# A transformer layer on one core: head buffers prepared during the projection, FFN weights turned in the last head group, query loads moved one group ahead

**Profile.** How to read it: one execution, slowest core, us unless ns; L and a number is a source line. 1 busy time by engine, 2 the same in 40 slices (tenths; PEclk the granted TensorE clock), 3 DMA queues, 4 the chain that set the end, 5 groups by cost and what they waited for, 6 DMA issues and landing times. The chain is left out here.

```text
span 1437.9 us, 34913 instructions
## 1 busy us (share of the span) xinstructions
PE 1284.3 (89%) x11332; PEld 1077.6 (75%) x11332; DVE 1035.3 (72%) x2081; ACT 752.7 (52%) x1134; POOL 603.8 (42%) x704
## 2 busy tenths in 40 slices
PE   6988915999999998999999994799999999999997
PEld 5877814777777777777777763689999999999986
DVE  4874554656666666666666642699999999999996
ACT  3333300555555555555555553466666666666664
POOL 0130052222112222112222200698888888888885
PEclk9999965999999999999999997799999999999999
DMA  7999966787777778777778713322222222222200
GB/s 237 314 314 282 327 137 91 97 120 118 105 105 112 106 114 116 104 109 109 108 112 119 104 33 102 75 64 61 75 62 72 63 71 65 68 67 67 67 31 30
DMA packets 182649, 162.87 MB, mean 113 GB/s; under 512 B 86668, under 2 KB 154892, under 8 KB 176396
## 3 DMA queue, kind: packets, MB, share of 16 engines
q1 hardware_dynamic: 182600, 162.24, 55.2%
HBM read 90.18 MB, written 61.54 MB: 106 GB/s over the span
## 5 line engine op out<-in xcount | busy, mean ns | idle before, releaser
L783 ACT ACTIVATE at_prob<-at_exp_ps 128x1024 f32<-128x1024 f32 x320 | 310.6, 1022 | 290.6 <-PE at_exp_ps L628 290.6
L816 DVE TENSOR_REDUCE at_mx<-at_max_ps 128x2 f32<-128x384 f32 x480 | 249.7, 553 | 189.5 <-PE at_max_ps L613 189.3
L586 POOL CAST at_qs<-at_q_in 64x2048 fp32r<-64x2048 f32 x64 | 121.2, 1894 | 490.7 <-DMA at_q_in<-parts 469.3
L613 PE MATMUL at_max_ps<-at_ks,at_qs 128*128 128x192 f32 (+1 forms) x992 | 184.9, 297 | 86.6 <-POOL at_qs L586 43.3
L613 PEld LDWEIGHTS at_max_ps<-at_ks,at_qs 128*128 128x128 f32 x992 | 154.6, 200 | 136.1 <-issue 105.6
L628 PE MATMUL at_exp_ps<-at_qs,at_ks 128*128 128x128 f32 (+2 forms) x1056 | 212.0, 340 | 0.5 <-DMA at_qs<-at_m_lo 0.5
L645 PE MATMUL at_o_ps<-at_prob,at_vals 128*17 128x64 f32 (+3 forms) x4608 | 201.0, 287 | 0.0
L628 PEld LDWEIGHTS at_exp_ps<-at_qs,at_ks 128*128 128x128 f32 x1056 | 154.4, 195 | 14.6 <-ACT at_prob L783 1.6
L645 PEld LDWEIGHTS at_o_ps<-at_prob,at_vals 128*17 128x17 f32 x4608 | 123.3, 98 | 47.9 <-issue 20.1
L1096 PE MATMUL fi_gu_ps<-fi_wgu_hi,fi_ax_hi 128*128 128x512 f32 (+1 forms) x384 | 145.2, 378 | 1.8 <-DVE fi_h L1279 1.8
L1097 PE MATMUL fi_gu_ps<-fi_wgu_hi,fi_ax_lo 128*128 128x512 f32 (+1 forms) x384 | 145.0, 378 | 0.0
(11 more groups left out here) (150 smaller groups left out, 2751.4 us busy)
## 6 DMA issues: line engine op xcount, KB each, us to landing
at_q_in<-parts SPq DMA_DIRECT2D x192, 128.0 KB, 4.6
at_ks<-parts SPq DMA_DIRECT2D x192, 128.0 KB, 7.7
parts<-pr_part_hi SPq DMA_DIRECT2D x32, 512.0 KB, 4.5
parts<-pr_part_lo SPq DMA_DIRECT2D x32, 512.0 KB, 6.3
v_scr<-pr_v_out SPq DMA_DIRECT2D x32, 272.0 KB, 7.2
at_vals<-v_scr SPq DMA_DIRECT2D x64, 136.0 KB, 7.4
fi_x_kept<-fi_x SPq DMA_DIRECT2D x64, 136.0 KB, 2.0
pr_x_in<-in_L_attn_x_dram SPq DMA_DIRECT2D x16, 512.0 KB, 7.1
```

The source lines that it names most:

```text
L586: pool.tensor_copy(qs[buf][rows, :, j], q_in[buf][rows].rearrange("p (b i) -> p b i", i=BLK)).then_inc(q_spread, 1)
L613: last = pe.matmul(out[:, i * WIN:i * WIN + n], q[:, qb].rearrange("p j i -> p (j i)"), k[:, qb * BLK:qb * BLK + n], start=True, stop=True)
L783: act.activation(prob[:, u], exp_ps[u % 2][:], ACT.Exp, scale=SCALE).then_inc(exp_done, 1)
L816: dve.tensor_reduce(mx[buf][:, 2 * w + 1:2 * w + 3], max_ps[v % 2][:, 0:2 * WIN].rearrange("p (i k) -> p i k", i=2), AX.X, ALU.max).then_i ...
```

**Starting point.**

| what | before |
|---|---|
| device time, median of 3 | 1430.97 us |
| the profiled execution's own time | 1439.81 us |
| its span | 1437.9 us |
| TensorE (PE) busy | 1284.3 us, 89% |
| VectorE (DVE) busy | 1035.3 us, 72% |
| ScalarE (ACT) busy | 752.7 us, 52% |
| GpSimd (POOL) busy | 603.8 us, 42% |
| query loads `at_q_in`, 128 KB each, x192 | 4.6 us from issue to landing |
| key loads `at_ks`, 128 KB each, x192 | 7.7 us from issue to landing |
| value loads `at_vals`, 136 KB each, x64 | 7.4 us from issue to landing |

**Task.**

```python
q, k, v = (x @ Wq + bq), (x @ Wk + bk), (x @ Wv + bv)       # split into 16 heads of 16
out0 = softmax(q_block0 @ k_all.T * scale) @ v_all           # the first block sees every token
outw = softmax(q_block_i @ k_{i, i-1, i+1}.T * scale) @ v    # the others see three blocks
x = layernorm(x + (concat(out0, outw) @ Wo + bo))
# fp4_quant_dequant rounds blocks of 16 values to the FP4 grid with one scale per block
gate, y = fp4_linear(x, w_gate), fp4_linear(x, w_up)         # 256 -> 704
x = layernorm(x + fp4_linear(silu(gate) * y, w_down))        # 704 -> 256
```

**Patch.** Buffers 0 and 1 and their semaphores now exist from the projection on (`Heads`). GpSimd zeroes and marks buffer 0 at the start of the projection and buffer 1 after the weights are rounded; the marker rows are written by GpSimd instead of by DMA. SyncE loads groups 0 and 1 at projection tiles 9 and 13, and GpSimd spreads their queries there. Buffer 2 is zeroed and marked at the start of `attend`. In the steady loop the queries of group g+3 are loaded after the values of g+2, where those of g+2 were loaded ahead of its keys. The last group loads the quantised FFN weights and transposes them in the slots where the next group's maxima would stand; `finish` loses its weight block.

```diff
+def preset_buffer(pool, heads, i):
+    q, qs, k, vals, done = heads.q_in[i], heads.qs[i], heads.ks[i], heads.vals[i], heads.preset[i]
+    by_four = lambda a: a.rearrange("p (b f i) -> p b f i", f=MARKS, i=BLK)
+    def mark(a, base, fill):
+        return pool.affine_select(out=by_four(a), in_=by_four(a), compare_op=ALU.not_equal, fill=fill, base=base,
+                                  pattern=[[0, NBLK // MARKS], [1, MARKS], [0, BLK]], channel_multiplier=-1)
+    pool.memset(q[:], 0.0).then_inc(done, 1)
+    pool.wait_ge(done, 1)
+    pool.memset(vals[:], 0.0).then_inc(done, 1)
+    pool.wait_ge(done, 2)
+    pool.memset(k[:].bitcast(F32), 0.0).then_inc(done, 1)
+    pool.wait_ge(done, 3)
+    pool.memset(qs[:].bitcast(F32), 0.0).then_inc(done, 1)
+    for j in range(GH):
+        first, at = 4 + 7 * j, j * HROWS + M_AT
+        rows = q[at:at + EXTRA]
+        pool.wait_ge(done, first)
+        mark(rows, 0, UNSEEN).then_inc(done, 1)
+        pool.wait_ge(done, first + 1)
+        mark(rows, MARKS, UNSEEN).then_inc(done, 1)
+        pool.wait_ge(done, first + 2)
+        pool.tensor_copy(k[at:at + EXTRA, BLK:BLK + N], rows).then_inc(done, 1)
+        pool.wait_ge(done, first + 3)
+        pool.memset(k[at:at + 2, BLK:BLK + N].bitcast(F32), 1.0).then_inc(done, 1)
+        pool.wait_ge(done, first + 4)
+        pool.memset(rows, 0.0).then_inc(done, 1)
+        pool.wait_ge(done, first + 5)
+        mark(rows, 2, 1.0).then_inc(done, 1)
+        pool.wait_ge(done, first + 6)
+        pool.memset(q[at:at + EXTRA, 0:BLK], 0.0).then_inc(done, 1)
+    pool.wait_ge(done, BUF_PRESETS)
...
 # project, SyncE
+        LOAD_AT = (9, 13)
+                if (t := at(0)) and isinstance(t.n, int) and t.n in LOAD_AT:
+                    load_group(LOAD_AT.index(t.n))
+            def load_group(g):
+                for i in range(2):
+                    sp.wait_ge(stored[i], 16 * STORES * PER // 2)
+                sp.wait_ge(heads.preset[g], BUF_PRESETS)
+                load_queries(sp, heads, parts, g, g)
+                load_keys(sp, heads, parts, g, g)
+                load_values(sp, heads, v_scr, g, g)
...
 # project, GpSimd
+            preset_buffer(pool, heads, 0)
+            for w in range(3):
+                round_weight(w)
+            preset_buffer(pool, heads, 1)
+            for g in range(EARLY_BUFS):
+                spread_queries(pool, heads, g, g, 0)
...
 # attend, SyncE
-            for g in range(2):
-                load_q(g, g)
-                load_k(g, g)
-                mark(g)
-                load_v(g, g)
-            sp.wait_ge(buf_zeroed[2], ZEROED)
-            mark(2)
+            load_q(2, 2)
             maxima(0, 0)
-            def body(g, buf, loads, has_prev, has_next):
+            def body(g, buf, loads, has_prev, has_next, more=True):
                 if loads:
-                    load_q(g + 2, (buf + 2) % BUFS)
                     load_k(g + 2, (buf + 2) % BUFS)
+                if not has_next:
+                    load_weights()
                 if has_prev:
                     store(g - 1, 0)
                 if loads:
                     load_v(g + 2, (buf + 2) % BUFS)
                 if has_prev:
                     store(g - 1, 1)
+                if more:
+                    load_q(g + 3, buf)
                 if has_next:
                     maxima(g + 1, (buf + 1) % BUFS)
...
             def load_q(g, buf):
                 wait(sp, q_spread, (g - BUFS + 1) * GH)
                 if isinstance(g, int) and g < BUFS:
-                    sp.wait_ge(buf_zeroed[buf], ZEROED)
+                    sp.wait_ge(preset[buf], BUF_PRESETS)
...
+            def load_weights():
+                sp.wait_ge(q_spread, GROUPS * GH)
+                for w in range(3):
+                    sp.dma_start(wq4[w], wq_scr[:, W_AT[w]:W_AT[w] + W_COLS[w]]).then_inc(w_loaded[w], 16)
+                sp.dma_start(wo_raw, wo.rearrange("(c p) n -> p c n", p=P)).then_inc(wo_in, 16)
...
 # attend, GpSimd
+            preset_buffer(pool, heads, BUFS - 1)
...
 # attend, TensorE, in the last group
+            def turn_weights(n):
+                src, cols, rows, hi, lo = turns[n]
+                if n == 0:
+                    pe.wait_ge(max_taken, GROUPS * MAXES)
+                pe.wait_ge(w_loaded[src], 16)
+                wait(pe, w_lo_done, n - 1)
+                for k, col in enumerate(cols):
+                    last = pe.transpose(max_ps[n % 2][0:rows, k * P:(k + 1) * P], wq4[src][:, col:col + rows], ident[:])
+                last.then_inc(turned, 1)
...
                     for v in range(first, until):
                         if ahead >= 1:
                             max_unit(g + 1, nbuf, nturn, v)
+                        elif v - EARLY < len(turns):
+                            turn_weights(v - EARLY)
...
 # attend, ScalarE, in the last group (VectorE takes the rest with weight_lo)
+            def weights_hi(first, until):
+                for n in range(first, until):
+                    src, cols, rows, hi, lo = turns[n]
+                    act.wait_ge(turned, n + 1)
+                    act.activation(hi, max_ps[n % 2][0:rows, 0:hi.shape[1]], ACT.Copy, scale=SIXTH).then_inc(w_hi_done, 1)
...
 # finish
-            @wblock.sync
-            def _(sp):
-                sp.dma_start(wo_raw[:], wo.rearrange("(c p) n -> p c n", p=P)).then_inc(wo_in, 16)
...
-                    last.then_inc(turned, 1)
```

More of the change, by code:

```diff
@@ L15 @@
 from contextlib import ExitStack
+from dataclasses import dataclass
 import concourse.bass as bass
@@ L54 @@
 K_PART = (0, 0, 1)
+PART_AT = (0, 16, 48)
+HROWS = P // GH
+M_AT = 32
+MARKS = 4
+EXTRA = 2 + MARKS
+UNSEEN = -2.0 ** 100
+QK_LOADS, V_LOADS = GH * len(Q_PART), 2
+BUFS, EARLY_BUFS = 3, 2
+BUF_PRESETS = 4 + GH * 7
+W_PARTS = 2 * (DC * 2 * FF + FC * D + DC * D)
 MAGIC = 1.5 * 2.0 ** 22
@@ L117, in make_identity, with head_buffer @@
                        pattern=[[-1, P]], channel_multiplier=1).then_inc(sem, 1)
-def project(nc, x, wq, bq, wk, bk, wv, bv, w_gate, w_up, w_down, parts, v_scr, wq_scr):
+@dataclass
+class Heads:
+    ident: object
+    ident_ready: object
+    q_in: list
+    qs: list
+    ks: list
+    vals: list
+    preset: list
+    q_loaded: list
+    k_loaded: list
+    v_in: list
+    q_spread: object
+def head_buffer(ctx, nc, i):
+    sb = lambda n, s, d: ctx.enter_context(nc.sbuf_tensor(f"at_{n}{i}", s, d))
+    return (sb("q_in", [P, N], F32), sb("qs", [P, NBLK, GH, BLK], F32R), sb("ks", [P, N + 2 * BLK], F32R),
+            sb("vals", [P, PAIRS + 1, GH, VC], F32))
@@ new lines, in spread_queries, with load_queries @@
+def spread_queries(pool, heads, g, buf, turn):
+    pool.wait_ge(heads.q_loaded[buf], (turn + 1) * 16 * QK_LOADS)
+    wait(pool, heads.q_spread, g * GH)
+    for j in range(GH):
+        rows = slice(j * HROWS, (j + 1) * HROWS)
+        pool.tensor_copy(heads.qs[buf][rows, :, j], heads.q_in[buf][rows].rearrange("p (b i) -> p b i", i=BLK)
+                         ).then_inc(heads.q_spread, 1)
+def load_queries(sp, heads, parts, g, buf):
+    rows = parts[:, 0].rearrange("s b c (h r) n -> s (b c h) r n", r=GROWS)
+    for j in range(GH):
+        for part, at in zip(Q_PART, PART_AT):
+            sp.dma_start(heads.q_in[buf][j * HROWS + at:j * HROWS + at + DH], rows[part, g, j * DH:(j + 1) * DH]
+                         ).then_inc(heads.q_loaded[buf], 16)
@@ new lines, in load_keys, with load_values @@
+def load_keys(sp, heads, parts, g, buf):
+    rows = parts[:, 1].rearrange("s b c (h r) n -> s (b c h) r n", r=GROWS)
+    for j in range(GH):
+        for part, at in zip(K_PART, PART_AT):
+            sp.dma_start(heads.ks[buf][j * HROWS + at:j * HROWS + at + DH, BLK:BLK + N].bitcast(F32),
+                         rows[part, g, j * DH:(j + 1) * DH]).then_inc(heads.k_loaded[buf], 16)
+def load_values(sp, heads, v_scr, g, buf):
+    v_g = v_scr[g // HG, g % HG]
+    out = heads.vals[buf][:].rearrange("p t j r -> p t (j r)")
+    sp.dma_start(out[BLK:P, 0:PAIRS], v_g[BLK:P, 0:PAIRS]).then_inc(heads.v_in[buf], 16)
+    sp.dma_start(out[0:BLK, 1:PAIRS + 1], v_g[0:BLK, 1:PAIRS + 1]).then_inc(heads.v_in[buf], 16)
@@ L374, in _, with attend @@
             run_steps(dve, TILES, 1, step, peel=PEEL)
-def attend(nc, parts, v_scr, attn_scr):
+def attend(nc, parts, v_scr, attn_scr, wo, wq_scr, heads, weights):
     UNITS, MAXES, CH = 10, 20, 2
@@ L398, in attend @@
         sem = lambda n: ctx.enter_context(nc.semaphore("at_" + n))
[L399 to L403, removed]
+        for kept, more in zip((heads.q_in, heads.qs, heads.ks, heads.vals), head_buffer(ctx, nc, BUFS - 1)):
+            kept.append(more)
+        ident, q_in, qs, ks, vals = heads.ident, heads.q_in, heads.qs, heads.ks, heads.vals
         prob = sb("prob", [P, UNITS, 1024], F32)
@@ L414, in attend @@
         t_ps = ps("t_ps", [P, 512], F32)
[L416 to L423, removed]
```

(108 more changed lines are left out.)

128 lines of the change are left out of this document (20 added, 108 removed).

**After the run.** Slower: a run takes 7.7% more time than it did.

The changed kernel takes 1542.26 us, the median of 4 runs (1538.91 to 1543.91), where the kernel before took 1432.08 us beside it: a ratio of 1.0771, 95% interval 1.0745 to 1.0797. It is slower by 110 us. The profiled execution has a span of 1537.0 us, 99 us more than the one before.

What follows compares the result with a forecast made beforehand. The kernel was taken to follow TensorE in the attention loop and an idle seam on either side; loop 36, first seam net 3 and second net 4 us saved sum to 43, so 1388 us, between 1366 and 1412.

Steps and rivals of the forecast that it cites:

- The loop: Attention loop: queries moved behind the values end TensorE's waits for keys; up to 45 us freed, 36 us saved expected.
- some of it back: Attention loop: queries issued just ahead of the maxima cost part of the up to 45 us, leaving 36 us saved.
- the risk that the maxima come late: Attention loop, within the 1449 us slower case: maxima late behind queries, loop keeps 1.6 us per group; 0.03 for slower.
- The other half of the step: Attention loop: keys start about 3 us sooner with an emptier queue, covering the 1.6 us waits for keys.
- The gain from the early queries: Attention loop: keys no longer issued behind six query loads, freeing up to 45 us over about 28 groups.
- The projection: Projection: 3.6 MB of added loads at a DMA share of 1.01 and 303 GB/s lose about 12 us.
- The first border: Between projection and attention: early buffers let first scores start near 235 instead of 249.50; 15 us saved, net 3 after projection.
- The second border: Between attention and `finish`: the 17 us weight block goes, the last group pays for weights and transposes; net 4 us saved.

**Why the prediction was wrong.**

**The main cause.** The changed kernel lost 110 us because in the attention loop the small transfers of the row maxima came to stand behind six query loads of 128 KB, and these loads had become slower through the new rows of the third of the three copies that are loaded of each head's 16 rows (a burst of six took 6.09 us instead of 5.67). The maxima landed 4.7 us after issue instead of 1.9, TensorE waited 2.1 us per group for them, and behind 21 of 22 such waits it ran at 1.2 GHz for a while, 6.83 us in the group looked at: the granted clock of the loop fell from 0.98 to 0.87 and a group took 22.5 us on average instead of 19.5. With the query loads put back ahead of the keys the changed kernel took 1462.88 us. With only the issue order of the three copies changed, so that the second and third no longer follow each other onto rows 32 apart (16 to 31 and 48 to 63), it took 1457.60 us. With just the new place of the query loads and the new rows put into the kernel before, that one went to 1522.68 us; with the new place alone it stayed at 1430.42 (one run each). What the first two of these runs still lose against the kernel before beside them, 34 and 27 us, lies by their profiles in the projection, 22 us longer, and in the loop, 20 and 16 us longer; the border between projection and attention gives 13 us back and the stretch behind the loop 5.

**The loop, forecast 36 us faster, measured 93 us slower.** (It is taken from the first scores of group 0 to those of group 31.) The step that failed is that the queries "now go out just ahead of the maxima that the next scores need, so I expect some of it back", sized at 9 of 45 us. The direction was seen, and so was the risk that the maxima come late; the size was not. The other half of the step held: the waits for keys, 1.6 us per group, went away. But even the new place of the query loads alone, put into the kernel before, brought no gain: the key waits were gone, waits for maxima of 0.85 us each had come, and it took 1430.42 us in its one run beside 1428.80. Two things were missing. The forecast did not look at which rows the loads write; that the third copy moved to rows 48 to 63 is a part of the change that its description leaves out, and it added about 1 us to the landing of the maxima. And the forecast put 1 us of waiting at 1 us of time: with ten more matmuls per group in front of the wait, which kept TensorE busy, the changed kernel took 1467.14 us and its loop 65 us less, so about two thirds of the loop's loss was the clock that fell after the waits.

**The gain from the early queries, forecast at up to 45 us, was there to be had.** With the query loads placed right behind the keys, instead of behind the values, the loop took 559.3 us, 45 us less than in the profile of before, with 0.4 us of waiting left and at a clock of 1.00. The kernel took 1396.75 us, 32 us less than before, in spite of the losses in the projection. That both figures are 45 is partly luck: the forecast summed waits alone, and in the run the clock rose too, from 0.98 to 1.00, which is some 12 of 604 us.

**The projection, forecast to lose 12 us, lost 24.1.** The forecast counted the added bytes against a full DMA share. What the trace shows is the queue: the 14 issues of a group's loads took 8 us, the input of a later tile stood behind them and then took 10.2 us to land, and TensorE waited 13.6 us at the first group and 12.7 us at the second; in all it waited 16 us more for its input than before. This was read from the trace and not tried apart.

**The first border, forecast to save 15 us behind the projection, saved 11.8.** The mechanism was as forecast: the first scores waited, 21.3 us, because the query load of group 2 stood in the queue ahead of group 0's maxima until buffer 2 was marked, 33.4 us after the stage began (32 us had been reckoned). From there to the first scores it was 10.6 us, where 9 had been reckoned.

**The second border, from attention to `finish`, forecast to save 4 us.** The stretch behind the first scores of the last group became 6.6 us shorter, but the wait for the weights, 4.6 us, stands ahead of that mark. The net gain of some 2 us is of the size forecast.

**What to carry to other kernels.**

A load that is moved ahead in time must still be looked at in its queue: what small, urgent transfer is issued next behind it, and how long the load keeps it from landing. A short wait on TensorE can cost more than twice its length when the clock falls after it (here 2.26 us of idling and then 6.83 us at half the clock); the granted clock in the stretch and the durations of equal matmuls before and after the wait show this, and busy shares hide it. When a diff moves rows of a buffer, compare the durations of single packets before and after, not only the bytes.

**What the runs showed of the hardware.**

Two 16-row loads that follow each other onto rows 16 to 31 and 48 to 63 slow each other: 23.5% to 32.0% of the 8 KB packets took over 1.1 us in the five kernels that issue them so, and none in the three that do not. The Trainium skill's page "SBUF — State Buffer", section "Door 1: The DMA port swizzle", puts rows that lie 32 apart within one half of 64 rows on one port, and the runs agree: the same loads in another order, with no two such neighbours, had no slow packet.

More work on TensorE made a kernel 75 us faster, 1467.14 against 1542.26 us, because it stood in the place of waits after which the clock fell in the other: the granted clock of the loop was 1.00 against 0.87.

Two points stay open. Waits for maxima of 2.1 us per group went with a clock of 0.87, and key waits of 1.6 to 1.7 us (longest 2.7) with one of 0.97 to 0.98. The length of a wait alone does not make the difference: with the query loads put back ahead of the keys, key waits of 2.3 and 2.5 us passed without a fall of the clock, and with the new place and rows in the kernel before all 24 waits for maxima were followed by one, those of 1.1 and 1.2 us too. What else decides was not tried. Nor is it shown why, with the slow packets gone, the changed kernel's loop stays some 17 us longer, apart from the last group, than that of the kernel before with the new place of the loads alone.
